# Cross-attention on one core: the second batch's probabilities turned one step later, and rows of x turned through four PSUM banks

## The diff under test

In steps after the first, the second batch's probabilities (of the step before) are turned after the first three of eight score blocks; they were turned at the end of their own step. ScalarE and VectorE split them at the start of the next step, ScalarE behind its split of Wo. For the turning of x, odd tiles go to the two banks `t_ps`, even tiles to `s_ps`, and a tile waits for the split of the tile two before it. In the second half it also waits until `t_ps` has been read by the last step.

```diff
--- before.py
+++ after.py
@@ -1065,6 +1065,7 @@
             step(XPAIRS * hf + XPAIRS - 1, XPAIRS - 1, XKV - 1, 1, last=True)
 
         sum_bank = lambda n, t, j: (gu_ps if spread(n) and t % 2 else o_ps)[j][:]
+        x_bank = lambda t, i: (t_ps if t % 2 else s_ps)[i][:]
         first = lambda pr: isinstance(pr, int) and pr == 0
 
         @block.sync
@@ -1196,9 +1197,9 @@
                     pe.wait_ge(x_first[t // 2], 16)
                     rows = acc[:, t]
                 for i in range(2):
-                    pe.wait_ge(x_split[i], HT * hf + t + CR)
+                    pe.wait_ge(x_split[i], HT * hf + max(t - 1, 0) + CR)
                     for k in range(TPB):
-                        last = nc.tensor.transpose(s_ps[i][:, k * P:(k + 1) * P], rows[:, (4 * i + k) * P:(4 * i + k + 1) * P], c.ident[:])
+                        last = nc.tensor.transpose(x_bank(t, i)[:, k * P:(k + 1) * P], rows[:, (4 * i + k) * P:(4 * i + k + 1) * P], c.ident[:])
                     last.then_inc(x_turned[i], 1)
                 if t % 2:
                     compute_g(XPAIRS * hf, BU * hf, 0, hf, (t // 2,))
@@ -1221,6 +1222,8 @@
                     for b in range(HB):
                         for i, blocks in enumerate((range(0, 3), range(3, 6), range(6, KD))):
                             score(n, uses, b, blocks)
+                            if b == 0 and i == 0 and not first(pr):
+                                turn_p(n - 1, 1)
                             mix_last(3 * b + i)
                             if i < OJ:
                                 next_u(OJ * b + i)
@@ -1230,14 +1233,15 @@
                     turn_p(n, 0)
                     next_g((2, 3))
                     mix_last(7)
-                    turn_p(n, 1)
 
                 pairs(pe, hf, step)
+                turn_p(XPAIRS * hf + XPAIRS - 1, 1)
                 for t in range(HT):
                     mix(XPAIRS * hf + XPAIRS - 1, BU * hf + BU, 1, t)
                     if hf + 1 < HALVES:
                         for b in range(HB):
                             pe.wait_ge(s_copied[b], XPAIRS * (hf + 1) + CR)
+                            pe.wait_ge(pT_split[b], XPAIRS * (hf + 1) + CR)
                         turn_x(hf + 1, t)
 
         @block.scalar
@@ -1273,7 +1277,7 @@
             def split_x(hf, t):
                 for i in range(2):
                     act.wait_ge(x_turned[i], HT * hf + t + 1)
-                    nc.scalar.copy(xT[0][:, 4 * i:4 * i + 4, t * P:(t + 1) * P], s_ps[i][:].rearrange("p (k t) -> p k t", k=4)).then_inc(x_hi, 1)
+                    nc.scalar.copy(xT[0][:, 4 * i:4 * i + 4, t * P:(t + 1) * P], x_bank(t, i).rearrange("p (k t) -> p k t", k=4)).then_inc(x_hi, 1)
                 if t % 2:
                     split_g(XPAIRS * hf, t // 2)
 
@@ -1282,6 +1286,8 @@
             for hf in range(HALVES):
                 def step(n, pr, kv, slot, last=False):
                     split_wo(n)
+                    if not first(pr):
+                        split_p(n - 1, 1)
                     for b in range(HB):
                         for i in range(OJ):
                             split_u(n, slot, OJ * b + i)
@@ -1297,9 +1303,9 @@
                     if not last:
                         split_g(n + 1, 2)
                         split_g(n + 1, 3)
-                    split_p(n, 1)
 
                 pairs(act, hf, step)
+                split_p(XPAIRS * hf + XPAIRS - 1, 1)
                 if hf + 1 < HALVES:
                     for t in range(HT):
                         split_x(hf + 1, t)
@@ -1351,7 +1357,7 @@
                 for i in range(2):
                     dve.wait_ge(x_hi, 2 * HT * hf + 2 * t + i + 1)
                     xh, xl = (x[:, 4 * i:4 * i + 4, t * P:(t + 1) * P] for x in xT)
-                    nc.vector.tensor_tensor(xl, s_ps[i][:].rearrange("p (k t) -> p k t", k=4), xh, ALU.subtract).then_inc(x_split[i], 1)
+                    nc.vector.tensor_tensor(xl, x_bank(t, i).rearrange("p (k t) -> p k t", k=4), xh, ALU.subtract).then_inc(x_split[i], 1)
                 if t % 2:
                     split_g(XPAIRS * hf, t // 2)
 
```

## What the kernel has to compute

```python
q = (query @ Wq + bq).reshape(B, L, NKV, G, HDIM)
k_, v_ = jnp.split(kv @ Wkv + bkv, 2, axis=-1)
scores = jnp.einsum('blkgd,bmkd->bkglm', q, k) * scale
attn = jax.nn.softmax(scores, axis=-1)
o = jnp.einsum('bkglm,bmkd->blkgd', attn, v).reshape(B, L, NHEAD * HDIM)
return o @ Wo + bo
```

## Baseline

| what | before |
|---|---|
| median of 3 runs | 2290.62 us (2290.35 to 2291.04) |
| profiled execution, own time | 2289.83 us |
| its span | 2288.1 us |
| TensorE busy in the span | 2213.4 us (97%) |
| 1040 to 1470 us, steps of the first half: TensorE busy | 425.8 of 430 us |
| the same: VectorE, ScalarE, GpSimd busy | 331.7, 172.7, 111.2 us |
| 1560 to 1980 us, steps of the second half: TensorE busy | 416.1 of 420 us |
| granted TensorE clock in both stretches | 1.00 |

### Profiler output for the unedited kernel

One profiled execution on the slowest core, in us unless ns is written; L12 is line 12 of the kernel. 1 busy time (PEld: TensorE's weight loads), 2 busy tenths in 40 slices (PEclk: granted clock), 3 DMA queues, 4 the chain that ended last, 5 costly groups with the idle time before them and its releaser, 6 DMA issues. The chain is left out here.

```text
span 2288.1 us, 39531 instructions
## 1 busy us (share of the span) xinstructions
PE 2213.4 (97%) x12466; PEld 1889.0 (83%) x12466; DVE 1666.9 (73%) x2973; ACT 1102.9 (48%) x2453; POOL 974.3 (43%) x1106
## 2 busy tenths in 40 slices
PE   8999999999999799989999999989999999989997
PEld 7888788888888688978888888878888888879997
DVE  4765499999999644547777777777777777776665
ACT  4221299999999200353443433443344433444442
POOL 4554288888888666212222222212222222232221
PEclk9999999999999899999999999999999999999998
DMA  5444255444444263632122212263122212132111
GB/s 191 150 132 133 90 139 146 111 110 110 110 110 100 100 229 149 239 129 74 55 73 73 73 55 73 74 216 115 55 73 73 73 56 72 55 121 74 73 63 48
DMA packets 134041, 240.07 MB, mean 105 GB/s; under 512 B 50176, under 2 KB 59392, under 8 KB 133984
## 3 DMA queue, kind: packets, MB, share of 16 engines
q1 hardware_dynamic: 127648, 216.26, 30.4%
q10 hardware_dynamic: 6336, 23.07, 2.5%
HBM read 165.87 MB, written 52.43 MB: 95 GB/s over the span
## 5 line engine op out<-in xcount | busy, mean ns | idle before, releaser
L1348 DVE TENSOR_TENSOR acc<-o_ps,acc 128x512 f32<-128x512 f32 x504 | 337.7, 687 | 103.7 <-PE o_ps L1187 96.2
L646 POOL TENSOR_TENSOR probs<-probs,share 128x128 f32<-128x128 f32 (+3 forms) x520 | 360.2, 724 | 70.2 <-DVE share L615 70.2
L1422 POOL TENSOR_TENSOR xp<-xp,xshare 128x512 f32<-128x512 f32 x64 | 66.8, 1044 | 636.4 <-DVE xshare L1337 636.4
L1258 ACT CAST uh<-gu_ps 64x512 fp32r<-64x512 f32 x256 | 148.8, 581 | 305.2 <-PE gu_ps L1147 302.0
L565 ACT ACTIVATE probs<-sc,low 128x128 f32<-128x128 f32 (+3 forms) x524 | 292.3, 605 | 0.0
L1323 DVE TENSOR_TENSOR ul<-gu_ps,uh 64x512 fp32r<-64x512 f32 x256 | 176.3, 689 | 86.4 <-ACT uh L1258 84.6
L619 DVE TENSOR_TENSOR pTl<-tp,pTh 128x512 fp32r<-128x512 f32 (+1 forms) x258 | 210.2, 815 | 6.6 <-ACT pTh L570 1.1
L1157 PE MATMUL s_ps<-x1Th,gh 128*128 128x512 f32 x512 | 208.8, 408 | 1.5 <-DVE x1Tl L1354 0.8
L1415 POOL TENSOR_TENSOR xwol<-xwo_raw,xwoh 128x512 fp32r<-128x512 f32 x128 | 161.7, 1295 | 113.4 <-ACT xwoh L1252 113.4
L1187 PE MATMUL o_ps<-uh,xpTh 128*128 128x512 f32 x504 | 203.7, 404 | 2.3 <-DVE acc L1348 2.3
L1157 PE MATMUL s_ps<-x1Tl,gh 128*128 128x512 f32 x512 | 202.9, 396 | 0.0
(11 more groups left out here) (224 smaller groups left out, 5504.4 us busy)
## 6 DMA issues: line engine op xcount, KB each, us to landing
wq_raw<-in_wqT_dram SPq DMA_DIRECT2D x32, 1024.0 KB, 4.9
xwo_raw<-in_xa_wo_dram SPq DMA_DIRECT2D x32, 1024.0 KB, 4.8
qT<-qs SPq DMA_DIRECT2D x396, 64.0 KB, 1.8
x_raw<-in_xT_dram SPq DMA_DIRECT2D x32, 256.0 KB, 3.1
qs<-qk_hi SPq DMA_DIRECT2D x32, 256.0 KB, 2.0
qs<-qk_lo SPq DMA_DIRECT2D x32, 256.0 KB, 2.0
rest<-both SPq DMA_DIRECT2D x64, 128.0 KB, 2.2
attended<-both SPq DMA_DIRECT2D x64, 128.0 KB, 2.3
```

Of the source, the lines that this page charges most:

```text
L646: nc.gpsimd.tensor_tensor(s, s, share[:, j, q:q + 1].to_broadcast([P, PW[q]]), ALU.mult).then_inc(shared, 1)
L1348: nc.vector.tensor_tensor(a, sum_bank(n, t, j), a, ALU.add).then_inc(added[j], 1)
```

## Measured

The kernel now needs 1.1% less time.

| | before | after |
|---|---|---|
| median | 2290.83 us (2290.35 to 2291.32, 4 runs) | 2265.89 us (2264.99 to 2266.64, 4 runs) |
| profiled execution, own time | 2289.83 us | 2266.59 us |
| its span | 2288.1 us | 2264.8 us |

The ratio after to before is 0.9891, with a 95% interval of 0.9874 to 0.9908: the kernel is 1.1% faster, by 24.9 us of the medians and 23.3 us of the two spans.

The account below looks back on a forecast made before the run. TensorE was taken to bound cross-attention's steps, two banks the first half's turning of x. 2290.6 - 13.8 - 3.9 + 0.4 = 2273.3 us, put at 2274; 2270 to 2281 us in 8 cases of 10.

Parts of the forecast that it names:

- The wait at the end of a step: Cross-attention, before turning the second batch's probabilities: the 0.46 us wait for GpSimd vanishes at 30 of 32 steps, 13.8 us.
- Turning x in the first half: First half's turning of x: two banks bound it; with four, VectorE sets the pace, four pairs give 0.97 us each, 3.9 us.
- VectorE and ScalarE with less time in hand: Cross-attention steps: both get the second batch's probabilities about 2 us later, yet no new wait is expected.
- The path to a slower kernel: VectorE's later split makes each product wait for sums: 1 us in 30 steps, about 2303 us; slower given 0.03.
- The second half's turning: Turning x, second half: products and loads of rows stand between tiles, so four banks bring nothing.
- The new wait for the last split: Turning x, second half: waiting for the last split of probabilities costs perhaps 0.4 us.
- a wait that might turn up elsewhere: No place named: part of the wait may reappear, so the summed 2273.3 us was put at 2274.

## Review

### Why the prediction was right in direction and too small

**The main cause.** TensorE bounds cross-attention's steps. At the end of each it waited for GpSimd to scale the second batch's probabilities. Behind three blocks of scores that wait is gone, and the steps fell from 31.12 and 31.32 us in turn to 30.60 us; over both halves the steps gained 18.5 us (461.84 and 461.80 us fell to 452.49 and 452.61). The later turning alone gave 18.4 us; with the turning at its old place and GpSimd's scaling of that batch cut to an eighth, the kernel gained 19.0 us. The four PSUM banks for the turning of x gained 5.1 us alone.

**The wait at the end of a step: mechanism right, term too small.** The prediction took 0.46 us for 30 steps, 13.8 us, from the late start of the turning, and it measured 18.5 us. The 0.46 us were there and went. This term left out what the wait did behind itself. A turning that had waited was followed by its score after 0.41 us, one that had not by the next matmul after 0.35 us; that is 0.06 us a step, 1.8 us in all. And at every edge of the loop (the return from one pass of two steps to the next, six in each half) the gap was 0.58 us, which is 0.17 us more, and the step with the edge in it was 0.19 to 0.20 us longer. With the turning carried across the edge and its wait left as it was, all steps took 31.1 us in place of 31.1 and 31.3 in turn; both halves were 2.4 us shorter, 0.20 us for each of twelve edges. With the wait cut and the turning ahead of the edge, the edge cost nothing either. The three parts make 18.0 us (13.8, 1.8 and 2.4). The last 0.5 us are in the first step of each half, which gained 0.80 and 0.72 us where 0.52 us is the rule: its wait was longer than the one that was read, 0.49 and 0.50 us in the brackets against 0.30.

How a wait can lay open an edge is not shown; one reading is this: with matmuls still queued, TensorE's instruction stream gets through the edge while the array works, and behind a wait it has nothing queued but four short transposes. The runs show only the condition (edge behind a waited turning: 0.17 us of gap; edge ahead of it, or behind a turning that found its data: none); the queue itself is in no view.

**Turning x in the first half: mechanism right, term too small.** The prediction expected 3.9 us, from 4.24 us for a pair of tiles against 3.27 us of VectorE's busy time, for four pairs. VectorE did set the pace, but the stretch fell from 18.89 to 12.84 us, by 6.0 us. First, VectorE's instructions overlap at their ends: two of 1.28 us and one of 0.68 us start 2.99 us apart as a group, not 3.24; for four pairs that is 1.1 us more than the prediction had (4 times 3.27 less 2.99). Second, the first pair was not like the one that was read. It took 5.44 us before (988.44 to 993.88), and in it TensorE's granted clock was low. The windows of the kernel before there (span of the window, busy us and instructions of PE, PEld, DVE, ACT and POOL, then the granted clock, the share of DMA and GB/s):

```profile
988.40:990.40 2.00, 1.06 (x8) 0.85 (x8) 0.67 (x2) 1.07 (x2) 1.10 (x4) 1.00 0.43 70
990.40:992.40 2.00, 1.84 (x10) 1.87 (x11) 0.83 (x3) 0.59 (x1) 0.04 (x1) 0.58 1.00 403
992.40:994.40 2.00, 2.00 (x12) 2.00 (x12) 1.16 (x2) 0.86 (x2) 0.00 (x0) 0.57 0.59 121
```

The granted clock is 0.58 and 0.57 in two of them, a mean over stretches at 2.4 and at 1.2 GHz; from 992 to 994 us it is 0.50, the lower level throughout. TensorE had stood idle for 1 us ahead of the first tile and, after 1.06 us of work, for 1.05 us more until VectorE had read the banks. The eight transposes and eight products behind that took 3.32 us (990.56 to 993.88); the same sixteen took 2.11 us in the third pair (1000.42 to 1002.53), so the clock cost 1.2 us. The two parts are 2.3 us by this estimate, where 2.1 us were missing. The two other kernels with two banks (the later turning alone; the scaling cut) stretched the same transposes and products to 3.12 us each, and none of the three kernels with four banks did so; there the first hole is as long and the second is missing. That the second hole took the clock down is not shown beyond this: there is one execution of each kernel, and at another place holes did not decide it. At the end of the last step TensorE waited 1.82 us for VectorE's sums in both kernels. In the kernel before, 0.89 us more followed behind six matmuls, and the granted clock stayed at 1.00 (2007 to 2013 us); in the kernel after, the clock fell right behind the first wait (0.66 and 0.77 from 1985 to 1991 us). The Trainium skill, "TensorE: Matmul & The Clock Gate", section "What's actually happening", says that the array runs at 1.2 GHz when it has been idle and at 2.4 GHz once it is busy. This trace agrees on the two levels, with 1.00 and, in its lowest window, 0.50 (992 to 994 us).

**VectorE and ScalarE with less time in hand: right.** The prediction expected no new wait from their later splits, and none appeared in the steps: between 1040 and 1450 us TensorE waits for nothing in the kernel after, where it waited 3.9 us in 13 places before. VectorE ended its split of the late probabilities at 1243.01 us (1242.32 and 0.69) and both sums by 1244.2 us, 1.5 us before the next product began at 1245.67. The path to a slower kernel, each product waiting for its sums, did not come about.

**The second half's turning: right.** Four banks were expected to bring nothing there. With them alone the seam between the halves took 52.12 us, against 51.84 us before, and what TensorE waited for between two tiles was loads of rows (1.1 us in 3 places before; 0.9 us in 3 with the banks alone). The new wait for the last split showed as 0.3 us, where 0.4 us had been allowed. The seam as a whole came out 0.1 us shorter with both changes.

**The sum.** The forecast of 2274 us was 8.1 us too high: it had 16.6 us of gain, and the medians gave 24.9 us, the two spans 23.3 us. By the spans the steps were 4.7 us out (18.5 for 13.8) and the turning of x 2.1 us (6.0 for 3.9); 0.7 us had been held back for a wait that might turn up elsewhere and did not; the seam gave 0.5 us more than forecast, and the stretch from the first score to the first Wo product 0.2 us. Against that, 1.1 us more passed ahead of the turning of x and 0.5 us more behind the last step's first Wo product, neither of which was forecast. The 1.6 us between medians and spans are no more than what separates executions: the four runs of the kernel after spread over 1.7 us.

### What to carry to other kernels

The idle time in brackets, 0.30 us, was well below what the wait cost here (0.52 us a step, and 0.72 us at an edge). Compare the distance between the same instruction in two neighbouring steps, and look whether odd and even steps differ. A wait right ahead of a loop's edge cost the edge as well, so put the work that waits behind something that covers it, or at least on the far side of the edge. When TensorE is fed through two banks by slower engines, read the first tiles by themselves too, with their granted clock: here the first pair took 5.44 us and a later one 4.24.

### What the runs showed of the hardware that was not expected

- A return to the loop's start cost TensorE 0.17 us of gap behind a turning that waited (0.58 against 0.41 us), 0.20 us by the step, and nothing behind a turning that found its data (0.35 us with the edge and without).
- Four transposes that had waited for their data held the next matmul back for 0.41 us, those that had not for 0.35 us.
- Two holes of 1 us in TensorE's work with 1.06 us of work between them came ahead of a fall of the clock to its lower level in all three kernels with two banks (granted 0.58 and 0.57 over 4 us in the kernel before). The first hole alone, in all three with four banks, did not. At the end of the last step the clock fell in the kernel after, in that with the turning ahead of the scores and in that with the scaling cut (0.66, 0.69 and 0.63 over 3 us), and stayed at 1.00 in the other three, whatever the banks; no run explains that.
- The three kernels with four banks are later than those with two in the projection of the context's keys and values, though the code up to there is the same: the first matmul behind its first chunk of weights starts at 944.9 us in all three, against 943.8, 944.3 and 944.4 us, in one execution of each. No run explains that; it takes 0.5 to 1.1 us from what the banks give in these traces.
